# A layer with four-bit weights: first gate weights made before the stage change, three down pieces moved

## The edit

A class Opening holds the tiles of the gate-and-up weights and lays them over c_hi and c_lo. In project_context it loads both chunks of the first gate weights after the last product, and makes the first chunk there on VectorE, GpSimd and ScalarE; gate_and_up then begins with the second. The last pair makes one down piece instead of four; two more are made beside the second unit of the second pair, and one more beside the second unit of the third. The stores of down pieces come ahead of the hidden rows in units that also make row sums. project_down lays 16 chunks of its weights over c_hi and c_lo, and the rest into a tile of its own.

```diff
+            sp.wait_ge(y_product, 2 * PAIRS)
+            for chunk in range(2):
+                opening.load(sp, chunk)
             store_rows(PAIRS - 1)
...
                 if not last:
                     dve.wait_ge(x1_done, 2 * i + 1)
                     read_product(i + 1, 0)
+                else:
+                    dve.wait_ge(y_product, 2 * PAIRS)
+                    opening.unpack(dve)
                 x_norm.on_vector(dve, i, lambda s: dve.wait_ge(x1_done, 2 * i + s + 1), lambda s: X1[:, s, :],
...
             body(PAIRS - 1, last=True)
+            opening.trail(dve)
             cut_turned(PAIRS - 1)
...
+            opening.lead(act)
             cut_turned(PAIRS - 1)
...
+            opening.scale(pool)
...
-        places = [1] if p == 0 and q + 1 < PAIRS and q != PLAIN else [0, 1] if q + 1 == PAIRS else []
-        for place in places:
+        for place in {0: [1] if q != PLAIN else [],
+                      1: [0, 1] if q + 1 < PAIRS and role(q + 1) == "rest" else [0] if role(q) == "rest" else []}[p]:
...
-            for k in range(AT_START + 2):
+            for k in range(AT_START, AT_START + 2):
                 load(k)
...
-                if role(q) != "up":
+                downs_first = role(q) != "up" or u in made_beside
+                if downs_first:
                     for number in down_in.get(u, []):
                         store_down(number)
...
                 if k >= AT_START:
-                    dve.wait_ge(cut_lo, cut_no[unit_of[k][0], weight_cuts(unit_of[k][0])[-1]])
+                    of, beside_p = unit_of[k]
+                    dve.wait_ge(cut_lo, cut_no[of + 1, "W1"] if kind == DOWN and beside_p and i == 0 else
+                                cut_no[of, weight_cuts(of)[-1]])
...
-            for k in range(AT_START):
+            for k in range(1, AT_START):
                 unpack(k)
-            for name in weight_cuts(0):
+            for name in weight_cuts(0)[1:]:
                 cut(0, name)
...
+class Opening:
...
+    def unpack(self, dve):
+        nc = self.nc
+        dve.wait_ge(self.raw_loaded[0], 48)
+        nc.vector.tensor_scalar(self.nibbles[:, 0, :], self.raw[:, 0, :], 4, 15, ALU.logical_shift_right, ALU.bitwise_and)
+        nc.vector.tensor_scalar(self.nibbles[:, 1, :], self.raw[:, 0, :], 15, None, ALU.bitwise_and
+                                ).then_inc(self.unpacked, 1)
+        dve.wait_ge(self.unpacked, 1)
+        nc.vector.tensor_tensor(self.w[:, 0], self.nibbles[:], self.zeros[:, 0, :].unsqueeze(1).broadcast_to([P, 2, BANK]),
+                                ALU.subtract).then_inc(self.shifted, 1)
+
+    def scale(self, pool):
+        pool.wait_ge(self.shifted, 1)
+        self.nc.gpsimd.tensor_tensor(self.w[:, 0], self.w[:, 0], self.scales[:, 0, :].unsqueeze(1)
+                                     .broadcast_to([P, 2, BANK]), ALU.mult).then_inc(self.scaled, 1)
+
+    def lead(self, act):
+        act.wait_ge(self.scaled, 1)
+        self.nc.scalar.activation(self.w_hi[:, 0, 0:2, :], self.w[:, 0], ACT.Copy, scale=GS).then_inc(self.cut_hi, 1)
+
+    def trail(self, dve):
+        dve.wait_ge(self.cut_hi, 1)
+        self.nc.vector.scalar_tensor_tensor(self.w_lo[:, 0, 0:2, :], self.w[:, 0], GS, self.w_hi[:, 0, 0:2, :],
+                                            ALU.mult, ALU.subtract).then_inc(self.cut_lo, 1)
...
+        MOST = T * c_hi.shape[1] // D
+        wd = [c[:].rearrange("p k t -> p (k t)").rearrange("p (c d) -> p c d", d=D) for c in (c_hi, c_lo)]
+        wd_end = [sb(n, [P, CHUNKS - FIRST - MOST, D], F16) for n in ("wd_end_hi", "wd_end_lo")]
```

More of the change, by code:

```diff
@@ L8 @@
+import math
 from contextlib import ExitStack
@@ L27 @@
 WS = 1024.0
+GS = WS / 4
 QS = 16.0
@@ L813, in _, with project_context @@
                         add_pair(g, a, c)
-def project_context(nc, c_hi, c_lo, wo, wo_raw, wo_loaded, bo, x, x1_dram, ident, x2_hi, x2_lo, sem):
+def project_context(nc, c_hi, c_lo, wo, wo_raw, wo_loaded, bo, x, x1_dram, ident, x2_hi, x2_lo, opening, sem):
     KC, T = c_hi.shape[1], c_hi.shape[2]
@@ L970, in _, with gate_and_up @@
                 residual(i, False)
-def gate_and_up(nc, x2_hi, x2_lo, quantised, wd_hi, wd_lo, h_hi, h_lo, first, sem):
+            opening.scale(pool)
+def gate_and_up(nc, x2_hi, x2_lo, quantised, wd_hi, wd_lo, h_hi, h_lo, opening, first, sem):
     KC, T = x2_hi.shape[1], x2_hi.shape[2]
@@ L989, in gate_and_up @@
     GATE, UP, DOWN = range(3)
-    GS = WS / 4
     in_scale = 1.0 / (XS * GS)
@@ L1151, in gate_and_up @@
     T_MADE = 3 * 2 * JC
-    raw_loaded = [sem(f"e_raw_loaded{s}") for s in range(2)]
-    unpacked, shifted, scaled, summed = (sem(f"e_{n}") for n in ("unpacked", "shifted", "scaled", "summed"))
-    cut_hi, cut_lo = sem("e_cut_hi"), sem("e_cut_lo")
+    raw_loaded, unpacked, shifted, scaled = opening.raw_loaded, opening.unpacked, opening.shifted, opening.scaled
+    cut_hi, cut_lo, summed = opening.cut_hi, opening.cut_lo, sem("e_summed")
     down_hi, down_lo, down_hi_stored, down_lo_stored = (
@@ L1166, in gate_and_up @@
         sb = lambda n, s, d=F32: ctx.enter_context(nc.sbuf_tensor("e_" + n, s, d))
[L1167 to L1170, removed]
+        RAW, NIBBLES, ZEROS, SCALES = opening.raw, opening.nibbles, opening.zeros, opening.scales
+        W, S, SUMS, w_hi, w_lo = opening.w, opening.s, opening.sums, opening.w_hi, opening.w_lo
         t_hi, t_lo = (sb(n, [P, 3, JC, BANK], F16) for n in ("t_hi", "t_lo"))
         t0_hi, t0_lo = (first.tiles[i][:].rearrange("p (t j i) -> p t j i", t=3, j=JC) for i in range(2))
-        SUMS = sb("sums", [P, 3, BANK])
         DH, DL = sb("dh", [P, 2, BANK], F16), sb("dl", [P, 2, BANK], F16)
@@ L1186, in cut_of @@
             if name == "S":
-                return w[:, q % 2, S1:S4 + 1, :], S[:]
+                return w[:, q % 2, S1:S4 + 1, :], S
             i = ("W1", "W2").index(name)
@@ L1319, in _ @@
                 for name in hs(q):
-                    if role(q) == "up" and name == hs(q)[2]:
+                    if not downs_first and name == hs(q)[2]:
                         for number in down_in.get(u, []):
@@ L1777, in gate_and_up, with __init__, part, load @@
             + [(of, 16 * len(downs)) for of in (down_hi_stored, down_lo_stored)])
+class Opening:
+    def __init__(self, nc, sem, gate, c_hi, c_lo):
+        self.nc, self.gate = nc, gate
+        self.raw_loaded = [sem(f"e_raw_loaded{s}") for s in range(2)]
+        self.unpacked, self.shifted, self.scaled, self.cut_hi, self.cut_lo = (
+            sem(f"e_{n}") for n in ("unpacked", "shifted", "scaled", "cut_hi", "cut_lo"))
+        at = [0, 0]
+        def part(of, dims, dtype):
+            size = 2 if dtype == F16 else 4
+            n = math.prod(dims) * size // 2
+            flat = (c_hi, c_lo)[of][:].rearrange("p k t -> p (k t)")[:, at[of]:at[of] + n]
+            at[of] += n
+            names = "abcd"[:len(dims)]
+            return (flat if dtype == F16 else flat.bitcast(dtype)).rearrange(
+                f"p ({' '.join(names)}) -> p {' '.join(names)}", **dict(zip(names, dims)))
+        self.w_hi, self.w_lo = part(0, (2, 7, BANK), F16), part(0, (2, 7, BANK), F16)
+        self.nibbles = part(0, (2, BANK), I32)
+        self.w, self.raw = part(1, (2, 2, BANK), F32), part(1, (2, BANK), I32)
+        self.zeros, self.scales = part(1, (2, BANK), F32), part(1, (2, BANK), F32)
+        self.s, self.sums = part(1, (3, BANK), F32), part(1, (3, BANK), F32)
+    def load(self, sp, chunk):
+        words, scales, zeros = self.gate
+        run = P // RUNS
+        sp.dma_start(self.raw[:, chunk, :].rearrange("p (j i) -> p j i", j=RUNS),
+                     words.rearrange("(j p) i -> p j i", p=P)[:, :, chunk * P:(chunk + 1) * P]
+                     ).then_inc(self.raw_loaded[chunk], 16)
+        for table, dst in ((zeros, self.zeros), (scales, self.scales)):
+            sp.dma_start(dst[:, chunk, :], table[:, chunk * BANK:(chunk + 1) * BANK].unsqueeze(0)
+                         .broadcast_to([run, RUNS, BANK])).then_inc(self.raw_loaded[chunk], 16)
+    def unpack(self, dve):
[18 more added lines that the diff above has]
+                                            ALU.mult, ALU.subtract).then_inc(self.cut_lo, 1)
@@ L1793, in rows, with project_down @@
         return self.tiles[i][:, at:at + FIRST * 2 * P].rearrange("p (c t) -> p c t", c=FIRST)
-def project_down(nc, h_hi, h_lo, w_hi, w_lo, first, stored_before, x1_dram, out, sem):
+def project_down(nc, h_hi, h_lo, w_hi, w_lo, c_hi, c_lo, first, stored_before, x1_dram, out, sem):
     D = w_hi.shape[1]
@@ L1814, in project_down @@
         sb = lambda n, s, d=F32: ctx.enter_context(nc.sbuf_tensor("f_" + n, s, d))
-        wd_hi, wd_lo = (sb(n, [P, CHUNKS - FIRST, D], F16) for n in ("wd_hi", "wd_lo"))
+        MOST = T * c_hi.shape[1] // D
+        wd = [c[:].rearrange("p k t -> p (k t)").rearrange("p (c d) -> p c d", d=D) for c in (c_hi, c_lo)]
```

(28 more changed lines are left out.)

## The program it belongs to

```python
# T = 2048 tokens, D = 1024, 32 heads in 8 groups, inter = 2752
x = x + layernorm(attention(layernorm(x)) @ Wo + bo)      # causal, softmax
n = layernorm(x)
# w = (nibble - zero) * scale; nibbles packed two to a word, one scale and zero per 64 inputs
g, u = n @ Wg.T, n @ Wu.T
x = x + layernorm((silu(g) * u) @ Wd.T)
```

## The kernel as it stood

| | us |
|---|---|
| median of three runs | 2748.23 (2747.84 to 2748.58) |
| profiled execution: its time, its span | 2746.93, 2745.1 |
| TensorE (PE) busy | 2628.1 (96%) |
| VectorE (DVE) busy | 1608.5 (59%) |
| GpSimd (POOL) busy | 1164.5 (42%) |
| ScalarE (ACT) busy | 953.3 (35%) |

### Profiler output for the unedited kernel

How to read it: one execution, slowest core, us unless ns; L and a number is a source line. 1 busy time by engine, 2 the same in 40 slices (tenths; PEclk the granted TensorE clock), 3 DMA queues, 4 the chain that set the end, 5 groups by cost and what they waited for, 6 DMA issues and landing times. The chain is left out here.

```text
span 2745.1 us, 42051 instructions
## 1 busy us (share of the span) xinstructions
PE 2628.1 (96%) x17032; PEld 1113.8 (41%) x17032; DVE 1608.5 (59%) x1993; ACT 953.3 (35%) x1676; POOL 1164.5 (42%) x641
## 2 busy tenths in 40 slices
PE   6999899999999999999987999999999997999998
PEld 3445533333333333324443444444444443444443
DVE  6331778777787787825677688777777770101001
ACT  3111266666666666671112222332232220000000
POOL 0000177777777777771222334555555550100001
PEclk9999999999999999999998999999999998999999
DMA  4223101011010110003223322333333347332220
GB/s 172 81 77 97 31 17 30 17 46 30 17 30 17 43 33 17 2 1 128 94 76 106 94 74 92 107 111 101 113 109 105 106 143 264 113 120 72 72 72 31
DMA packets 180351, 209.93 MB, mean 76 GB/s; under 512 B 17620, under 2 KB 138708, under 8 KB 180180
## 3 DMA queue, kind: packets, MB, share of 16 engines
q1 hardware_dynamic: 175440, 198.11, 22.3%
q10 hardware_dynamic: 4740, 9.44, 0.9%
HBM read 146.28 MB, written 61.08 MB: 76 GB/s over the span
## 5 line engine op out<-in xcount | busy, mean ns | idle before, releaser
L788 POOL TENSOR_TENSOR c_prob<-c_prob 128x1024 f32<-128x1024 f32 (+1 forms) x285 | 600.2, 2125 | 517.7 <-ACT c_prob L651 515.3
L670 DVE TENSOR_REDUCE c_maxes<-c_s 128x2 f32<-128x1024 f32 (+3 forms) x640 | 645.6, 1058 | 198.8 <-PE c_s L500 198.8
L651 ACT ACTIVATE c_prob<-c_s 128x512 f32<-128x512 f32 (+1 forms) x1152 | 598.0, 571 | 300.3 <-PE c_s L522 185.0
L522 PE MATMUL c_s<-c_q,c_k 97*128 97x512 f16 (+3 forms) x1280 | 367.5, 353 | 10.1 <-ACT c_prob L651 1.7
L1346 PE MATMUL e_ps<-x_hi,e_w_hi 128*128 128x512 f16 x832 | 316.1, 380 | 15.4 <-DVE e_w_lo L1419 15.4
L1347 PE MATMUL e_ps<-x_lo,e_w_hi 128*128 128x512 f16 x832 | 316.0, 380 | 0.0
L1348 PE MATMUL e_ps<-x_hi,e_w_lo 128*128 128x512 f16 x832 | 315.9, 380 | 0.0
L537 PE MATMUL c_ctx<-c_prob,v_sb 128*32 128x512 f32 (+3 forms) x2560 | 293.7, 540 | 0.2 <-ACT c_c L635 0.2
L1731 POOL TENSOR_TENSOR e_w<-e_w,e_scales 128x1024 f32<-128x1024 f32 (+2 forms) x67 | 161.3, 2408 | 260.4 <-DVE e_w L1403 260.4
L522 PEld LDWEIGHTS c_s<-c_q,c_k 97*128 97x128 f16 x1280 | 111.4, 97 | 345.9 <-ACT c_prob L651 299.3
L77 DVE BATCH_NORM_STATS2 f_norm_stats<-f_yp 128x6 f32<-128x512 f32 x16 | 11.2, 699 | 409.0 <-PE f_yp L1884 409.0
(11 more groups left out here) (193 smaller groups left out, 3796.3 us busy)
## 6 DMA issues: line engine op xcount, KB each, us to landing
h_hi<-e_hh SPq DMA_DIRECT2D x84, 128.0 KB, 1.8
h_lo<-e_hl SPq DMA_DIRECT2D x84, 128.0 KB, 1.8
b_x<-L_attn_x SPq DMA_DIRECT2D x16, 512.0 KB, 6.3
c_q<-qk_hi SPq DMA_DIRECT2D x64, 128.0 KB, 3.1
d_x<-L_attn_x SPq DMA_DIRECT2D x16, 512.0 KB, 5.2
x_dram<-d_x SPq DMA_DIRECT2D x16, 512.0 KB, 2.6
f_x<-x_dram SPq DMA_DIRECT2D x8, 1024.0 KB, 7.0
out<-f_z SPq DMA_DIRECT2D x8, 1024.0 KB, 5.0
```

The lines of the kernel that those rows point to most:

```text
L522: last = nc.tensor.matmul(S2[:, h % 2, at:at + w], K[:, g % 2, k * P:(k + 1) * P], Q[:, g % 2, b, h, q:q + w], start=True, stop=not diag)
L651: nc.scalar.activation(prob(g, s, 0, w)[:, h, :], S2[:, h % 2, 0:w], ACT.Exp, scale=exp_scale).then_inc(exp_done, 1)
L670: last = nc.vector.tensor_reduce(MAXES[:, g % 2, t // TPB, heads, t % TPB, u], S1[:, heads, at:at + w], AX.X, ALU.max)
L788: return nc.gpsimd.tensor_tensor(one, one, two, ALU.add)
```

## Forecast, written ahead of the run

TensorE, busy 96% of the span, was taken as the bound, so only its waits counted. 2748.2 - 9.8 (early gate weights) - 11.6 (gap before down projection) + 1.0 (moved pieces) = 2727.8 us, range 2721 to 2735.

## On the chip

Change in run time: -0.29%.

The kernel with the change took 2740.01 us (median of nine runs, 2736.83 to 2742.35) where the kernel before took 2747.84 us (nine runs, 2742.79 to 2751.88): ratio 0.9971, 95% interval 0.9962 to 0.9981. It is faster by about 8 us; the forecast was 20 us.

What follows compares the result with a forecast made beforehand.

Steps and rivals of the forecast that it cites:

- Both savings: Gaps before the first gate matmul and before the down projection: forecast to shrink, gaining 9.8 us and 11.6 us.
- the term for the moved pieces: Three down pieces moved into the second and third pairs: VectorE may enter the fourth pair late, taken as 1 us.
- The early gate weights: Gap between context projection and first gate matmul: TensorE starts near 1446.5 instead of 1456.3, a gain of 9.8 us.
- the estimate of 2.5 us: Last x_lo cut before gate and up: delayed 2.5 us by unpacking, as a nibble instruction beside GpSimd took 2.56 us.
- The last unit without pieces: Gap before the down projection: falls from 17.3 to about 5.7 us, a gain of 11.6 us.
- strongest way to a slower kernel: Moved pieces each hold VectorE 6.4 us plus some 3.3 us; 29 us unabsorbed, about 2756 us; slower given 0.02.

## Looking back

### Why the prediction was half right

The change took 8 us off (2740.01 us in place of 2747.84, ratio 0.9971, 0.9962 to 0.9981), where 20 us were forecast. Both savings came in; the term for the moved pieces was 1 us and measured 15.8 us.

**The early gate weights: right in size, by another instruction than the one named.** The forecast was a gain of 9.8 us from making the first weights ahead of the change of stage, with the last cut of the rows that gate and up reads 2.5 us later and 0.8 us for the change of stage. From where TensorE falls idle to the first gate matmul it took 32.0 us before and 22.3 us after, 9.7 us less. The last cut ended at 1445.35, 2.2 us later in the span and 2.8 us later counted from the idle start, and TensorE started 0.6 us behind it. The delay was put down to a nibble instruction, as one had taken 2.56 us beside GpSimd. The two nibble instructions took 0.42 us each there, and what took long was the shift by the zeros behind them, 3.24 us in place of 1.23. That the estimate of 2.5 us came so near is partly luck. With the early weights alone the kernel took 2738.21 us, 10 us less than before.

**The last unit without pieces: right.** The forecast was a gap ahead of the down projection of 5.7 us in place of 17.3, since no down piece has to wait there for the store of the one before; it is 5.17 us. The store wait stands in the timeline of ScalarE in the kernel before, at its cut of the last unit's second piece:

```profile
2270.88 1.06 ACT L1611 ACTIVATE e_dh<-e_w 128x1024 f16<-128x1024 f32 x1 [9.78 <-DMA wd_hi<-e_dh]
```

With the third pair's second piece put back there as the last unit's only one, which has no such wait, the gap was 5.17 us as well.

**The cost of the moved pieces: the step that failed.** For the three down pieces that moved into the second and third pairs the prediction took 1 us, without a sum, as VectorE would enter the fourth pair late. The moved pieces cost 15.8 us: from the first gate matmul to the last gate-and-up matmul TensorE took 807.2 us before and 823.0 us after. This is the main cause of the outcome, and it belongs to the pieces, not to the early start: with the pieces moved alone the stretch took 823.5 us (2285.97 - 5.17 - 1457.35) and the kernel 2750.86 us against 2748.26; with the early weights alone it took 807.0 us. Within the noise the two halves of the change add: about -10 us and +2.6 us (an interval that reaches 0), and -8 us together.

The place was named in the prediction, in its strongest way to a slower kernel, but with another wait: each moved piece was to hold VectorE for a store wait of 6.4 us, for 29 us in all. Of the moved pieces one made VectorE wait for a store, for 2.09 us beside the second pair, as this row of the timeline of VectorE after the change shows:

```profile
1524.86 0.68 DVE L1425 SCALAR_TENSOR_TENSOR e_dl<-c_lo,e_dh 64x512 f16<-64x512 f32 x1 [2.09 <-DMA wd_lo<-e_dl]
```

That was mostly taken up: VectorE entered the third pair 86.0 us behind the first gate matmul in place of 85.4. In the third pair its units grew from 11.8 and 10.3 us to 16.1 and 15.6 us, beside 10.4 us of matmuls, and no row of VectorE or ScalarE there shows a wait for a store. A piece goes from VectorE to GpSimd to ScalarE and back, and VectorE's cut of it stands ahead of the next unit. The second unit, which had no piece, shows what one costs. VectorE had idled 4.44 us there before it could cut the weights; now the piece's first instructions fill that time, and VectorE idles 3.33 us for ScalarE's cut of the piece. The piece's own instructions took 3.56 + 0.41 + 1.23 + 1.23 = 6.4 us; with 0.41 us for the first, as where GpSimd does nothing, they would take 3.3 us. So the unit grew by 6.4 + 3.33 - 4.44 = 5.3 us. How much of this is the hand-overs and how much the long first instruction was not tried.

Nothing behind them takes up the 9.6 us: the sums of rows beside the fourth pair fill VectorE (20.23 of 20.80 us before the change). A larger piece in the fourth pair adds most of the rest (the pair's first unit took VectorE 26.2 us in place of 23.5, and 23.5 again with the order of the pieces changed so that one of 64 rows stands there), and from VectorE's entry to the third pair to TensorE's third product of the sixth pair it takes 1654.74 - 1532.02 = 122.72 us in place of 1652.12 - 1541.67 = 110.45 us. Since TensorE had waited 2.42 us at that product already, this stretch had no slack, and its 12.3 us go straight through. With the third pair's second piece put back into the last unit its unit took 10.3 us again and the kernel 2733.94 us.

The waits make 4.17 + 2.14 + 7.24 - 2.42 = 11.1 us of the 15.8. Most of the rest is TensorE's clock behind the two longer waits, which the prediction left out. In windows of the trace of after (start and end, length, busy us of PE, PEld, DVE, ACT and POOL with counts, granted clock, share of DMA, GB/s):

```profile
1601.90:1604.00 2.10, 2.08 (x7) 0.79 (x8) 2.06 (x4) 0.00 (x0) 0.00 (x0) 0.62 0.03 8
1604.00:1606.00 2.00, 2.00 (x7) 0.75 (x6) 1.93 (x4) 0.84 (x2) 0.00 (x0) 0.54 0.00 0
1606.00:1608.00 2.00, 2.00 (x11) 0.94 (x10) 1.97 (x4) 0.91 (x2) 0.00 (x0) 1.00 0.00 0
...
1654.70:1658.00 3.30, 3.26 (x8) 1.20 (x9) 2.81 (x4) 1.11 (x2) 1.15 (x1) 0.50 0.12 41
1658.00:1662.00 4.00, 4.00 (x14) 1.60 (x13) 3.96 (x5) 0.00 (x0) 2.34 (x1) 0.69 0.12 37
1662.00:1670.00 8.00, 8.00 (x39) 3.60 (x37) 7.90 (x13) 2.73 (x4) 0.00 (x0) 1.00 0.32 99
```

At clocks of 0.62 and 0.54 the first two windows lose 2.1 x 0.38 + 2.0 x 0.46 = 1.7 us against the full clock, and those from 1654.70 to 1662 lose 3.3 x 0.5 + 4.0 x 0.31 = 2.9 us. That is 4.6 us, and with the waits 15.7 of the 15.8. Seen from VectorE, the same 15.8 us are the 12.3 us, 0.7 us by which it enters the third pair later behind the first gate matmul, and 2.8 us behind the third product of the sixth pair, where the clock was low.

The 2.14 us wait has no releaser in the trace. VectorE's cut of the sixth pair's sums of weights, which that product reads, ends just ahead of it, as this row of the timeline of after shows (1642.24 + 2.41 = 1644.65; the product starts at 1644.75):

```profile
1642.24 2.41 DVE L1431 SCALAR_TENSOR_TENSOR c_hi<-c_lo,c_hi 128x1536 f16<-128x1536 f32 x1 [7.81 <-ACT c_hi L1614]
```

That this cut is the releaser is read from the times and not tested. VectorE's 7.81 us of idle time ahead of it stands in the kernel before as well, at the same length.

### What to carry to other kernels

Work that is moved off one engine's tail must be priced where it lands as a chain with its hand-overs, against the slack of that stretch and not against a busy share: a piece whose instructions take VectorE 3.3 us where nothing slows them took 6.4 us there and lengthened a unit by 5.3 us. A wait of the main engine on a helper downstream, here 2.42 us, says that the helper's chain has no slack on some stretch ahead of that point. Here what was added from the third pair on arrived there in full, 12.3 us, and of what was added beside the second pair 0.7 us did. One piece in the last unit left the last gap at 5.17 us; it was the second piece, with its store to wait for, that made the gap 17.3 us.

### What was not expected of the hardware

A nibble instruction on 128x512 words took VectorE 0.41 us while GpSimd did nothing (at 1553.71) and 3.56 us beside GpSimd (at 1550.22). These two rows of the timeline of GpSimd after the change cover the time of the long one (1550.22 to 1553.78):

```profile
1549.05 2.15 POOL L1770 TENSOR_TENSOR e_hl<-e_h,e_hh 64x512 f16<-64x512 f32 x1 [0.85 <-ACT e_hh L1658]
1551.17 2.34 POOL L1743 TENSOR_TENSOR c_lo<-c_lo 128x1024 f32<-128x1024 f32 x1
```

It begins inside the first of GpSimd's instructions and ends 0.3 us behind the second. A shift by the zeros in the context projection took 3.24 us beside GpSimd's residuals, as the timeline of VectorE after the change shows, where the same instruction took 1.23 us in gate and up. The two nibble instructions ahead of it were not held up beside the second of those residuals, which runs from 1430.36 to 1433.33:

```profile
1430.38 0.42 DVE L1831 TENSOR_SCALAR c_hi<-c_lo 128x512 int32<-128x512 int32 x1
1430.71 0.42 DVE L1832 TENSOR_SCALAR c_hi<-c_lo 128x512 int32<-128x512 int32 x1
1431.17 3.24 DVE L1835 TENSOR_TENSOR c_lo<-c_hi,c_lo 128x1024 f32<-128x1024 int32 x1
...
1446.84 1.23 DVE L1415 TENSOR_TENSOR c_lo<-c_hi,c_lo 128x1024 f32<-128x1024 int32 x1
```

The Trainium skill, in the page "GPSIMD Engine Reference", section 1, Specifications, says that GpSimd shares its SBUF interfaces with VectorE, whose instructions contend with it in a two-port mode or with two inputs from SBUF. With this the trace agrees in the shift by the zeros, which has two inputs from SBUF and took 3.24 us; of the nibble instruction, which has one, no run here shows the mode, and beside GpSimd it took 0.42 us as well as 3.56 us. How much of the 15.8 us is due to this was not tried.

TensorE kept its full clock behind waits of 2.4 us (a granted clock of 1.00 in the 7 us behind the one that the kernel with the early weights alone has). Behind the wait of 4.17 us two matmuls ran at the full clock and the next eight or so at or near half of it, and behind those of 5.17 and 7.24 us it was at half from the first matmul on. So the shorter gap before the down projection, 5.17 us, still pays for the fall to 1.2 GHz (a granted clock of 0.50 in the 3.9 us behind it, and in the 4.3 us behind the gap of 17.26 us before the change), and only its idle time is saved.
